# A graph network of three attention layers on one core: layer 1's node stage and table moved under the search's gathers, one piece of the one-hots moved to ScalarE

## What was changed

Layer 1's node stage moves on every engine to stand among the search's steps: VectorE runs two pairs of its chunks, then the count of level 2's first chunk, and so on, and makes the table's planes before level 3's counts. The copies of x for it move from GpSimd to VectorE. Level 2 and 3 gathers go to a ring of two buffers, so a chunk of gathers waits for the comparison that frees its buffer. The keys are gathered, turned into numbers and stored by chunks. The stores of planes and table are issued before the numbers, and the first block's numbers are loaded right after their stores. In layer 1 the last piece of the one-hots ("ort" 2) is made by ScalarE, as the distance from the partition's number and then relu(1 - distance). The diff, cut:

```diff
     KINDS = list(MADE)
+    LAST_MADE = KINDS[-1]
+    NV = len(KINDS) - 1
...
+    LO_PARTS = [(cs[0] * S, min(cs[-1] + 1, NB) * S) for cs in CHUNKS] + [(MS, TS)]
...
@@ GpSimd @@
             for i, cs in enumerate(CHUNKS):
-                for c in cs:
-                    gather(L2[:, c * C:(c + 1) * C], g2_d, runs_i[:, c:c + 1], level2_in[i])
+                if i == 2:
+                    pool.wait_ge(run2_ready, 1)
+                for c, to in places(i % 2, cs):
+                    gather(to, g2_d, runs_i[:, c:c + 1], level2_in[i])
             pool.wait_ge(sorted_out, 16)
             for i, cs in enumerate(CHUNKS):
-                pool.wait_ge(run2_ready, i + 1)
+                pool.wait_ge(run2_ready, (2, 3, 3)[i])
+                if i == 2:
+                    pool.wait_ge(start_ready, 1)
+                for c, to in places((i + 1) % 2, cs):
+                    gather(to, sorted_d, run2_i[:, c:c + 1], level3_in[i])
+            pool.wait_ge(tab_ready, 1)
+            for i, cs in enumerate(CHUNKS):
+                pool.wait_ge(start_ready, i + 1)
                 for c in cs:
-                    gather(L3[:, c * C:(c + 1) * C], sorted_d, run2_i[:, c:c + 1], level3_in[i])
-            pool.wait_ge(start_ready, 1)
-            for c in range(NB):
-                gather(keys[:, c * S:(c + 1) * S], sorted_flat, start_i[:, c:c + 1], keys_in)
+                    if c < NB:
+                        gather(keys[:, c * S:(c + 1) * S], sorted_flat, start_i[:, c:c + 1], keys_in[i])
...
@@ SyncE @@
+            planes_out(0)
+            for i, (a, b) in enumerate(LO_PARTS):
+                sp.wait_ge(lo_ready, i + 1)
+                sp.dma_start(lo_d[:, a // 4:b // 4], lo8.bitcast(I32)[:, a // 4:b // 4]).then_inc(lo_out, 16)
...
+            sp.wait_ge(lo_out, LO_STORES * 16)
+            for kind in KINDS:
+                numbers(0, kind)
...
@@ ScalarE @@
+            node_stage(0)
...
+                def last_one_hots(R, late):
+                    lo, hi = piece(LAST_MADE)
+                    if late:
+                        wait_alone(act, last_made, value(act, R))
+                    wait_alone(act, rb_in[LAST_MADE], value(act, R * 16 + 16))
+                    nc.scalar.activation(apart, rb[:, lo:hi], ACT.Abs, bias=minus_p[:, 0:1]).then_inc(apart_ready, 1)
...
+                    nc.scalar.activation(oh1[:, lo:hi], apart, ACT.Relu, bias=1.0, scale=-1.0,
+                                         saturate=False).then_inc(last_made, 1)
...
                     if late:
                         sigmoid(value(act, n - 1))
                     if first:
+                        last_one_hots(R, late)
                         turned_one_hots(t)
...
@@ VectorE @@
+            layer_weights(0)
+            nodes_of(0, True, range(0, 2))
+            level2(0)
+            nodes_of(0, True, range(2, 5))
+            level2(1)
+            nodes_of(0, True, range(5, NCH // 2))
+            wait_alone(dve, plane_steps, NCH * 4)
+            dve.sem_inc(q_ready, 1)
+            level2(2)
+            ns0 = Steps(nv, 0)
+            planes_of(ns0, work[:, 0:NB * C], resid_p)
+            for i in range(3):
+                level3(i)
...
+            for i, (a, b) in enumerate(LO_PARTS[:-1]):
+                ca, cb = a // S, b // S
+                dve.wait_ge(keys_in[i], (cb - ca) * 16)
...
...
-                    make(("ort", 2), R, (turn_one_hots, value(dve, R * NT)) if late else None)
                     if late:
                         masks(value(dve, R - 1), value(dve, R - 1))
                     hidden(R, R, 0)
```

More of the change, by code:

```diff
@@ L82, in gnn_kernel @@
     KINDS = list(MADE)
+    LAST_MADE = KINDS[-1]
+    NV = len(KINDS) - 1
     ROUNDS = -(-(E // S + NB) // XP)
     SLOW = ROUNDS * NB
+    NC1 = NB + 1
+    CHUNKS = [range(c, min(c + 33, NC1)) for c in range(0, NC1, 33)]
+    LO_PARTS = [(cs[0] * S, min(cs[-1] + 1, NB) * S) for cs in CHUNKS] + [(MS, TS)]
+    LO_STORES = 2 * len(CHUNKS) + 1
     LANES = max(n for n in range(1, P + 1) if E % n == 0)
@@ L162, in gnn_kernel @@
         rbase = take(1, I32)
+        lo_x, inv_x = take(XP * S, I32), take(XP * S)
+        PER = len(CHUNKS[0]) * C
+        cmp2 = total[0:NB, fields_at:fields_at + PER // 2].bitcast(BF16)
+        assert fields_at + PER // 2 <= small[0]
         assert small[0] <= NB * C
         cmp1 = extra[:].bitcast(BF16)[:, 0:NC1 * P]
-        L2 = work[0:NB, :]
-        L3 = tab_f[0:NB, 0:NC1 * C]
-        cmp2 = tab_f[0:NB, NC1 * C:NC1 * C + 33 * C // 2].bitcast(BF16)
+        ring = [mask_all[0:NB, u * PER:(u + 1) * PER] for u in range(2)]
         keys = extra[0:NB, 0:TS]
         keys_i = keys.bitcast(I32)
-        lo_i = tab_f[0:NB, 0:TS].bitcast(I32)
-        invalid = oh[0][0:NB, :].bitcast(BF16)[:, 0:TS]
-        rlo = oh[1][0:NB, :].bitcast(BF16)[:, 0:TS]
+        lo_i = work[0:NB, 0:MS].bitcast(I32)
         lo8 = mask_all[0:NB, :].bitcast(U8)[:, 0:TS + MS]
+        invalid = mask_all[0:NB, :].bitcast(U8)[:, TS + MS:TS + 2 * MS]
+        assert (TS + 2 * MS) // 4 <= NB * TT and 2 * PER <= NB * TT
         rb = work[:].bitcast(U8)[:, 0:TS + MS]
+        apart_at = (TS + MS) // 4 + 512
+        apart = work[:].bitcast(BF16)[:, 2 * apart_at:2 * apart_at + (CUTS[PIECES[2][1]] - CUTS[PIECES[2][0]]) * P]
         yv_at = OHW // 4
@@ L255, in gnn_kernel @@
         start_ready = sem("start_ready")
-        keys_in = sem("keys_in")
+        keys_in = [sem(f"keys_in{i}") for i in range(4)]
         pos_ready = sem("pos_ready")
@@ L453, in first_one_hots @@
             def first_one_hots():
[L455 to L458, removed]
                 def store(R, cols, done):
@@ L564, in layer @@
             def layer(l, first):
-                wait_alone(sp, q_ready, l + 1)
-                sp.dma_start(p_d.rearrange("b p k -> p b k"), p_all.rearrange("p (b k) -> p b k", b=NB)).then_inc(pq_out, 16)
-                sp.dma_start(table(q_d), w3).then_inc(pq_out, 16)
+                if not first:
+                    planes_out(l)
                 wait_alone(sp, pq_out, l * 32 + 32)
@@ L704, in layer @@
             def layer(l, first):
[L705 to L711, removed]
+                if not first:
+                    wait_alone(pool, layer_w, l + 1)
+                    with pool.Fori(0, NCH // 2) as j:
+                        c0 = pool.snap(j * 2)
+                        H = pool.snap((l * NCH + c0) * 2)
+                        for s in range(2):
+                            pool.wait_ge(xT_ps, H + 2 * s + 2)
+                            nc.gpsimd.tensor_copy(xs[:, s, :], x_cur[:, bass.ds((c0 + s) * (CB * C), CB * C)]).then_inc(xs_ready, 1)
                 wait_alone(pool, pq_out, l * 32 + 32)
@@ L753, in x_transposed, with node_stage @@
                 nc.scalar.copy(xT[:, first * P:(first + n) * P], banks[h][0:C, 0:n * P]).then_inc(xT_ready, 1)
+            def node_stage(l):
+                wait_alone(act, layer_w, l + 1)
+                nc.scalar.activation(warm[:], a2b[:], ACT.Sigmoid)
+                with act.Fori(0, NCH) as j:
+                    H = act.snap((l * NCH + j) * 2)
+                    for h in range(2):
+                        x_transposed(H, h)
+                    for h, (first_b, n) in enumerate(HALVES):
+                        act.wait_ge(f_ps, H + h + 3)
+                        act.wait_ge(pq_ps, H + h + 1)
+                        nc.scalar.activation(feat[:, first_b * P:(first_b + n) * P], banks[2 + h][:, 0:n * P], ACT.Relu,
+                                             bias=bcat[:, 0:1]).then_inc(f_ready, 1)
+            node_stage(0)
+            act.wait_ge(ctl_ready, 1)
+            n_slow = act.value_load(ctl[0:1, 1:2], min_val=1, max_val=SLOW)
+            act.wait_ge(colx_ready, 1)
             def root(r):
@@ L806, in layer @@
             def layer(l, first):
[L807 to L817, removed]
+                if not first:
+                    node_stage(l)
                 wait_alone(act, q_ready, l + 1)
@@ L888, in transpose_x, with node_stage, features, halves_of_hidden @@
                     mm.then_inc(xT_ps, 1)
+            def node_stage(l):
+                wait_alone(pe, layer_w, l + 1)
+                def features(H):
+                    for h, (b0, n) in enumerate(HALVES):
+                        pe.wait_ge(xT_ready, H + h + 3)
+                        pe.wait_ge(f_ready, H + h + 1)
+                        pe.matmul(banks[2 + h][:, 0:n * P], wcat[:], xT[:, b0 * P:(b0 + n) * P],
+                                  start=True, stop=True).then_inc(f_ps, 1)
+                def halves_of_hidden(H):
+                    for h, (b0, n) in enumerate(HALVES):
+                        pe.wait_ge(f_ready, H + h + 3)
+                        pe.wait_ge(pq_read, H + h + 1)
+                        for b in range(n):
+                            mm = pe.matmul(banks[4 + h][:, b * P:(b + 1) * P], feat[:, (b0 + b) * P:(b0 + b + 1) * P],
```

(101 more changed lines are left out.)

156 lines of the change are left out of this document (58 added, 98 removed).

## The computation

```python
# 12500 nodes, 412500 edges (src, dst), dst sorted; 3 such layers, then one plain graph convolution
for l in range(3):
    f1 = relu(x[row] @ nb_W[l] + nb_b[l])
    f2 = relu(x[col] @ self_W[l] + self_b[l])
    h = relu(concatenate([f1, f2], axis=1) @ att1_W[l] + att1_b[l])
    log_alpha = (h @ att2_W[l] + att2_b[l])[:, 0]
    mask = clip(sigmoid(log_alpha) * (ZETA - GAMMA) + GAMMA, 0.0, 1.0)
    rowsum = segment_sum(mask, row, num_segments=n) + 1e-06
    d_inv_sqrt = clip(rowsum ** (-0.5), 0.0, 10.0)
    vals = mask * d_inv_sqrt[row] * d_inv_sqrt[col]
    x = segment_sum(vals[:, None] * x[col], row, num_segments=n)
    out = out + x
```

## Where the time went without the edit

| what | value |
|---|---|
| median of the runs | 11320.22 us |
| profiled execution: its own time, and its span | 11321.7 us, 11319.8 us |
| TensorE, VectorE, ScalarE, GpSimd busy | 77%, 73%, 24%, 40% |
| 951 to 1348 us (gathers of the search): VectorE, GpSimd busy | 35.93 us, 298.11 us |
| 1405 to 1476 us (node stage): TensorE, VectorE, ScalarE, GpSimd busy | 63.12, 51.35, 32.25, 7.84 us |
| 1476 to 1516 us (planes of the table, stores): VectorE busy, DMA | 21.48 us in 6 instructions, 218 GB/s |
| 1516 to 3400 us (edges of layer 1): TensorE, VectorE, ScalarE busy | 1655.51, 1651.35, 792.36 us |
| making one-hots on VectorE, x588 | 780.6 us, mean 1328 ns |
| mean granted TensorE clock | 0.907 |

### One profiled run, no edit

How to read it: one execution, slowest core, us unless ns; L and a number is a source line. 1 busy time by engine, 2 the same in 40 slices (tenths; PEclk the granted TensorE clock), 3 DMA queues, 4 the chain that set the end, 5 groups by cost and what they waited for, 6 DMA issues and landing times. The chain is left out here.

```text
span 11319.8 us, 718911 instructions
## 1 busy us (share of the span) xinstructions
PE 8761.6 (77%) x288474; PEld 7810.4 (69%) x288474; DVE 8307.1 (73%) x13852; ACT 2737.1 (24%) x5816; POOL 4561.5 (40%) x4893
## 2 busy tenths in 40 slices
PE   0110078888888999788887999888888899969996
PEld 0110067777777888688887888678888788858885
DVE  9994288888887777666666777766666777777775
ACT  0110034444443333100001333300000233323332
POOL 0005511111116777111113777511111677757773
PEclk9655589999999999899998999999999999989997
DMA  1000156777765555465655555365555555545552
GB/s 24 0 0 20 20 176 218 220 220 221 220 201 146 151 151 151 121 177 173 176 174 150 151 151 152 105 177 176 173 177 172 142 151 151 151 113 152 151 151 74
DMA packets 1006558, 1635.93 MB, mean 145 GB/s; under 512 B 260806, under 2 KB 745388, under 8 KB 1005996
## 3 DMA queue, kind: packets, MB, share of 16 engines
q1 hardware_dynamic: 952200, 1581.31, 46.9%
q0 software_dynamic: 54272, 53.46, 2.8%
HBM read 1348.02 MB, written 286.27 MB: 144 GB/s over the span
## 5 line engine op out<-in xcount | busy, mean ns | idle before, releaser
L911 PE MATMUL bank<-tab,extra 128*64 128x64 bf16 x201684 | 4270.8, 198 | 902.3 <-issue 533.4
L911 PEld LDWEIGHTS bank<-tab,extra 128*64 128x64 fp8e4 x201684 | 3755.9, 113 | 1482.7 <-issue 1422.0
L689 POOL TENSOR_TENSOR planes<-planes 128x448 f32<-128x448 f32 (+1 forms) x2744 | 2641.5, 963 | 762.9 <-DVE planes L1573 652.0
L621 POOL DMA_INDIRECT xg<-q_table,ixb x588 | 646.9, 1100 | 4170.3 <-ACT ixb L761 3925.2
L797 ACT CAST bank<-planes 128x448 f32<-128x448 bf16 (+1 forms) x2744 | 1514.9, 552 | 2611.8 <-DVE planes L1566 1635.7
L1009 PE MATMUL bank<-planes,extra 128*128 128x192 bf16 x19992 | 2103.6, 247 | 15.6 <-POOL planes L689 8.4
L1445 DVE SCALAR_TENSOR_TENSOR extra<-bank,a2w 128x448 f32<-128x448 f32 (+1 forms) x2058 | 1319.6, 641 | 1026.5 <-PE bank L934 938.6
L1566 DVE TENSOR_TENSOR planes<-bank,mask_all 128x448 f32<-128x448 f32 (+2 forms) x2744 | 1710.7, 623 | 384.9 <-PE bank L911 269.9
L1573 DVE TENSOR_TENSOR planes<-planes,bank 128x448 f32<-128x448 f32 (+1 forms) x2744 | 1728.8, 630 | 125.9 <-ACT bank L797 125.9
L934 PE MATMUL bank<-plb,extra 128*128 128x64 bf16 x44982 | 1666.4, 197 | 9.0 <-issue 9.0
L1009 PEld LDWEIGHTS bank<-planes,extra 128*128 128x128 fp8e4 x19992 | 1581.3, 96 | 133.2 <-issue 12.0
(11 more groups left out here) (217 smaller groups left out, 3905.3 us busy)
## 6 DMA issues: line engine op xcount, KB each, us to landing
extra<-one_hots SPq DMA_DIRECT2D x1372, 368.0 KB, 3.2
extra<-one_hots SPq DMA_DIRECT2D x2156, 224.0 KB
extra<-one_hots SPq DMA_DIRECT2D x588, 192.0 KB, 2.4
one_hots<-extra SPq DMA_DIRECT2D x490, 224.0 KB, 2.0
one_hots<-extra SPq DMA_DIRECT2D x294, 368.0 KB, 3.2
work<-slot_rows_cols SPq DMA_DIRECT2D x196, 368.0 KB
work<-slot_rows_cols SPq DMA_DIRECT2D x294, 224.0 KB, 4.0
work<-slot_rows_cols SPq DMA_DIRECT2D x98, 192.0 KB
```

The lines of the kernel that those rows point to most:

```text
L621: nc.gpsimd.indirect_dma_start(out=to, out_offset=None, in_=table_d, in_offset=bass.IndirectOffsetOnAxis(ap=index, axis=0)).then_inc(done, 16)
L689: nc.gpsimd.tensor_tensor(tiles(yrl[:, 2, a * C:b * C]), tiles(yrl[:, 1, a * C:b * C]), upper[:, 1, a:b, :], ALU.subtract).then_inc(low_re ...
L911: mm = pe.matmul(bank[half * S:(half + 1) * S, i * C:(i + 1) * C], oct_[:, k * P + half * S:k * P + (half + 1) * S], tab[:, at:at + C], st ...
```

## Measured

New time over old: 1.0027, so close to no change.

The changed kernel takes 11353.44 us, the median of 12 runs (11347.79 to 11365.82), against 11323.79 us for the kernel before in as many runs (11319.51 to 11329.03). The ratio is 1.0027, with a 95% interval of 1.0018 to 1.0036: a little slower, where 165 us less had been forecast. The profiled execution spans 11362.2 us (before 11319.8), so it lies near the upper end of the changed kernel's runs.

| stretch | before | after | difference |
|---|---|---|---|
| start to the first one-hots | 1516.0 us | 1494.9 us | -21.1 us |
| first one-hots to the end of layer 1's mask pass (first sum of `dinv`) | 1883.8 us | 1933.8 us | +50.0 us |
| all the rest, whose work is the same | 7920.0 us | 7933.5 us | +13.5 us |

A forecast was written before the change was run, and what follows sets the result against it. Bounds: in front, work no two engines share; in the blocks, a chain between VectorE and TensorE. Gains of 112 us in front and 53 us in blocks sum to 165 us: likeliest 11155 us, from 11080 to 11215.

The forecast's parts named there:

- The time behind the last key: Between the last key and layer 1's edges: a third of number work plus slow-edge preparation stays, 33 us of 168.5 us.
- The gathers held up by long VectorE passes: In front: long VectorE passes, now under gathers, stop GpSimd's issue; charged 30 us, an estimate; passes of 0.6 us delay none.
- the other danger that had been named: In front: every VectorE pass moved under the gathers stops them, so the front gains only some 50 us.
- The gain in front: Before layer 1's edges: 135 us go, about 7 us more at the keys' gathers, 30 us charged; 112 us gained.
- The blocks: Layer 1's mask pass: without VectorE's last piece, masks start only some 0.55 us earlier; 53 us in 97 blocks.
- The block of 19.4 us from which the forecast started: Layer 1's blocks, bound by a chain passing between VectorE and TensorE, each some 88% busy.
- ScalarE's two passes: In each block, over 1,792 columns: about 3 us, fitting ScalarE's 5.7 us idle time before the turned one-hots.
- The path that was named for a slower kernel: ScalarE's passes hold up sigmoid or turned one-hots entirely: 290 us in 97 blocks against 112, so 11500 us; slower 0.03.

## Review

### Why the prediction was wrong

**The main cause.** The change was forecast at 165 us less and measured at 30 us more (11353.44 for 11323.79 us), because work that was counted as free to overlap with GpSimd's gathers is not. While indirect gathers are issued, TensorE's stream of instructions and the hand-offs between the other engines stop for stretches. In layer 1's mask pass this turned a saving into a loss: with its gathers left out the changed kernel took 11232.85 us in one run, 121 us less than its median with them, and its undisturbed blocks fell from 19.1 to 17.9 us; with the last piece of the one-hots back on VectorE such a block gains less than 0.1 us from leaving them out. In front of the edges, layer 1's node stage took 265 us under the gathers (two counts included) and 121 us with the gathers held back. In the changed kernel's own trace a pair of its chunks took 45 to 55 us beside gathers and 17.5 to 18.4 us while GpSimd stood still.

**The time behind the last key, forecast at 33 us.** It measured 33.2 us, for 168.5 before. This step was right.

**The gathers held up by long VectorE passes, forecast at 30 us.** Right as well, at about 33 us. The three gathers beside the passes that split the table into planes and the one beside the count after them took 22.4 us, for 3.9 us at 0.97 us each. The second and third chunk of keys each landed about 7 us later than their gathers' rhythm of 1.27 us gives. VectorE's short passes of 0.6 us delayed none of the gathers beside them, so the other danger that had been named, that every pass stops the gathers, did not come about. The Trainium skill, page "SBUF — State Buffer", section "SBUF: two separate sides", says that GpSimd cannot write the descriptors of a DMA that it issues while VectorE's copy from SBUF to SBUF in a fast mode holds the port that both share. This case's trace agrees: the gather beside a copy of 3.42 us took 3.87 us instead of 0.97. Here passes with two inputs did it too: a gather took 7.15 us beside one of 6.69 us.

**The gain in front, forecast at 112 us.** Measured 21.1 us. The step that failed is the unspoken one that the node stage would fit under the gathers. By its length before, 73 us of work would have gone into the 126 us of level 2's 99 gathers, whereas it lasted from 945 to 1210 us, and GpSimd waited 102.9 us for VectorE between its chunks. Two things made it long. The first was in the diff: the copies of x went from GpSimd to VectorE and stand at the top of each pair of chunks, behind the planes of the pair before. Even without gathers TensorE then idles 4.75 us a pair, and a pair takes 17.2 instead of 9.05 us; with the copies back on GpSimd and the gathers held back, the stage took 73 us again. So some 48 of the 192 us that the stage grew by belong to the copies, about 11 us to the two counts, and by difference some 133 us to the gathers. This second and larger part was in no row that had been read: of the 28 signals with which TensorE hands its results to VectorE in this stage, 14 came 0.3 to 24.3 us late, all of them in pairs that ran beside gathers; the other 14, and all 28 with the gathers held back, came within 0.01 us. With the stage's loops written out as straight code VectorE still once idled 52.1 us at such a hand-off, and GpSimd waited 83.5 us, so the loops are not the main cause.

**The blocks, forecast at 0.55 us less each.** The masks do start 0.45 us earlier. (The block of 19.4 us from which the forecast started was one in which the clock dipped; an undisturbed one took 18.4 us.) The step that failed is that nothing else in the seam would change. VectorE's piece had also delayed the first of the two gathers (1.83 us for 0.94), and it had kept the masks and the next hidden group away from them. Now the second gather follows 1.25 us after the first, just before VectorE finishes the masks and takes up TensorE's first group. TensorE has 1.3 us of gaps, and the signal for a group that had ended comes 2.2 us late, so VectorE idles 1.28 us with its inputs finished. Those 1.28 us, less the 0.45 us by which the masks start earlier, give 0.83 us; an undisturbed block is 0.7 us longer. With the piece alone put back on VectorE the mean block was 19.01 us, for 19.50. With the gathers left out of both kernels, the move saved 0.46 us a block, close to the forecast.

**ScalarE's two passes, forecast at 3 us and inside its idle time.** They measured 1.77 and 1.70 us, 3.47 us together, and delayed neither the sigmoid nor the turned one-hots. The path that was named for a slower kernel (ScalarE's passes at 290 us) is therefore not the one it took. With these passes in place and the gathers gone, the kernel was the fastest measured.

**What stays open.** Nothing here shows by which path an issued gather stops the other engines. Waiting for program code to be loaded is not it in the mask pass: the trace records the last load of code (packets of 16384 bytes) at 1540.8 us and the next at 3401.3 us, and none in the blocks between. It is also not settled what the front is worth by itself: with the piece back on VectorE the first one-hots came 22.9 us earlier than before, but the kernel took the same time (0.9997, interval 0.9987 to 1.0007), since the stretch from the end of layer 1's mask pass to the end of layer 3's, which is unchanged, took 5442.5 us in the profiled execution for 5421.8 us before, with granted clocks of 0.88 and 0.93 for 0.89 and 0.94 in the two stretches of 540 us with which layer 2 begins.

### What to carry to other kernels

Before work is moved under a run of indirect gathers, look in the trace for what the other engines do near a gather: an idle "issue" in the middle of a group of matmuls, at a fixed distance from each gather, points to a price that a hand-off can pay again and again. Then look whether an engine goes on long after the instruction that it waited for has ended. An instruction taken off one engine also takes away what it held apart; list what starts earlier without it. When a stage is moved, read the order on each engine anew: a copy of 0.39 us, moved to the engine that ends the stage, cost 8 us a pair.

### What the runs showed of the hardware

- Two gathers in each block cost 1.2 us of an undisturbed block when they fall into its critical seam (19.09 us with them, 17.88 without), and less than 0.1 us when a long VectorE pass stands there (18.41 and 18.34 us). TensorE's stops come about every 0.7 us, with single matmuls in between.
- Two such gathers make one signal of TensorE late in nearly every block: it was raised 2.2 us after the group's end in the changed kernel and 1.4 us in the kernel before. With the gathers left out, 647 of 648 of these signals came within 0.1 us.
- Under a run of gathers, one every 1.27 us, signals of TensorE came up to 24.3 us late, at a DMA share of only 0.06. With the stage written out as straight code VectorE once idled 52.1 us (DMA share 0.07). With the gathers held back no signal of the stage was late, and the longest wait inside it was 7.4 us, of ScalarE for TensorE.
- In a pair of chunks in which TensorE idles 4.75 us, its seven transposes take 1.67 us instead of 0.93 us. The granted clock of the stage was 0.91 with that idle time gone, and 0.71 with it.
- VectorE passes from SBUF to SBUF hold back a gather that GpSimd issues beside them: 3.87 us beside a copy of 3.42 us and 7.15 us beside a pass with two inputs of 6.69 us, for 0.97 us alone.
